# Two more units by four conventional products, the seven-product units in another order, and ScalarE's part of them rewritten, in a one-core graph-network block

## The diff under test

Units 2 and 3 become conventional too, with the blocks in another order. The other 12 units run P6, P2, P5, P7 where P5, P6, P2, P7 stood, with other signs of the sums. GpSimd still forms the sums of weights, now with additions alone; its indirect DMAs start behind the first `Tw` (of unit 4), 6 ahead of each later unit's, so 66 are placed before the last `Tw` and 94 after it, where 91 and 69 were. The sums of squares are read from PSUM by ScalarE instead of VectorE, and ScalarE takes over steps of the features and of the inverse. ScalarE's tables are loaded by hand, one set for the whole stage. Comparisons of keys come in halves.

```diff
-    PLAIN = 2
-    SCAT = 7
+    PLAIN = 4
...
-    CELLS_AT = {1: 0, 4: 1, 5: 2, 9: 3, 12: 4, 13: 5}
+    CELLS_AT = {1: ((0, 0), (0, 1)), 2: ((1, 0),), 3: ((1, 1),), 4: ((2, 0),), 5: ((2, 1),), 6: ((3, 0),),
+                8: ((3, 1),), 9: ((4, 0),), 10: ((4, 1),), 12: ((5, 0),), 13: ((5, 1),)}
+    NORM_AT = {2: 0, 3: 1, 4: 2, 6: 3, 7: 4, 8: 5, 10: 6, 11: 7}
...
+        PLAIN_ORDER = (("C11", BY), ("C21", BZ), ("C12", BX), ("C22", BW))
+        for u in range(1, PLAIN):
+            ORDER += [(u, name) for name, _ in PLAIN_ORDER]
...
             ORDER.append((u, "P1"))
             if u > PLAIN:
                 ORDER += [(u - 1, "P3"), (u - 1, "P4")]
-            ORDER += [(u, "P5"), (u, "P6"), (u, "P2"), (u, "P7")]
+            ORDER += [(u, "P6"), (u, "P2"), (u, "P5"), (u, "P7")]
...
+        def sum_of(u):
+            b = BY if u <= PLAIN else BX
+            return ps[:, b * 512:b * 512 + 1]
...
-            def tw_sums(u):
-                s0 = at["chunk", u, 0] % NR
-                w = raw[:, s0:s0 + 2, :].rearrange("p a (q n) -> p a q n", q=2)
-                for i in range(2):
-                    landed(pool, at["chunk", u, i])
-                if u > PLAIN:
-                    pool.wait_ge(w_lo, split_at(u - 1, "u"))
-                pool.tensor_tensor(Tw[:, 0:3:2, :], w[:, 1, :, :], w[:, :, 0, :], ALU.subtract).then_inc(pool_tw, 1)
-                pool.wait_ge(pool_tw, 2 * nth(u) - 1)
-                pool.tensor_tensor(Tw[:, 1, :], w[:, 1, 1, :], Tw[:, 0, :], ALU.subtract).then_inc(pool_tw, 1)
-                pool.wait_ge(pool_tw, 2 * nth(u))
-                pool.tensor_tensor(Tw[:, 3, :], w[:, 0, 1, :], Tw[:, 1, :], ALU.subtract).then_inc(tw_ok, 1)
+            pool.wait_ge(xf_ok, 7)
+            pool.tensor_tensor(Xf[1][:, :, :], Xf[2][:, :, :], Xf[1][:, :, :], ALU.subtract).then_inc(xf_ok, 1)
             def scatter(c):
                 if c % CPP == 0:
@@ -727,18 +731,33 @@
                     in_=copies[:, c:c + 1], in_offset=None, bounds_check=CELLS - 1, oob_is_err=True,
                     compute_op=ALU.add).then_inc(scattered[c % 2], 16)
-            def scattered_ahead(u):
-                compared = sum(v + (kind(v) == "Q") < u for v in CELLS_AT)
-                return min(SCAT * (u - PLAIN), CPP * compared)
-            tw_sums(PLAIN)
+            def t_sums(u):
+                s0 = at["chunk", u, 0] % NR
+                w = raw[:, s0:s0 + 2, :].rearrange("p a (q n) -> p (a q) n", q=2)
+                for i in range(2):
+                    landed(pool, at["chunk", u, i])
+                if u > PLAIN:
+                    pool.wait_ge(w_lo, split_at(u - 1, "u"))
+                steps(pool.tensor_tensor(Tw[:, 0:4:3, :], w[:, 0:4:3, :],
+                                         w[:, 2:3, :].to_broadcast([P, 2, HK * P]), ALU.add))
+                steps(pool.tensor_tensor(Tw[:, 1, :], Tw[:, 0, :], w[:, 3, :], ALU.add))
+                pool.tensor_tensor(Tw[:, 2, :], Tw[:, 1, :], w[:, 1, :], ALU.add).then_inc(tw_ok, 1)
+            done_by = [0]
+            def scatters(n):
+                for c in range(done_by[0], min(n, ET)):
+                    scatter(c)
+                done_by[0] = n
+            t_sums(PLAIN)
             for u in range(PLAIN + 1, NU):
-                for c in range(scattered_ahead(u - 1), scattered_ahead(u)):
-                    scatter(c)
-                tw_sums(u)
-            for c in range(scattered_ahead(NU - 1), ET):
-                scatter(c)
+                scatters(6 * (u - PLAIN))
+                t_sums(u)
+            scatters(ET)
...
+            def sum_out(u):
+                act.wait_ge(sums_ok, u + 1)
+                if u < NU:
+                    act.activation(sct[:, col(u):col(u) + 1], sum_of(u), ACT.Copy).then_inc(sum_read, 1)
+                else:
+                    act.activation(mw[:, WO_, :], w_sums_of(WO_), ACT.Copy).then_inc(sum_read, 1)
...
             def inverse(p, i):
                 act.wait_ge(feat_ok, 6 * p + 4 + i)
-                steps(act.activation(T1[1][:, :], Qs[:, i, :], ACT.Ln, bias=small[:, :], scale=ksum[:, i:i + 1]))
+                steps(act.activation(T1[0][:, :], Qs[:, i, :], ACT.Identity, bias=small[:, :],
+                                     scale=ksum[:, i:i + 1]))
+                steps(act.activation(T1[1][:, :], T1[0][:, :], ACT.Ln))
                 act.activation(T1[1][:, :], T1[1][:, :], ACT.Exp, scale=-1.0).then_inc(feat_exp, 1)
...
+            act.preload_act_table_set("natural_log_exp_and_others")
...
+                elif name == "P2":
+                    pe.wait_ge(sum_read, u + 2)
...
             for u in range(PLAIN, NU):
                 product(u, "P1")
+                sums(u + 1)
                 if u > PLAIN:
                     product(u - 1, "P3")
-                if u + 1 < NU:
-                    sums(u + 1)
-                else:
-                    sums_wo()
-                if u > PLAIN:
                     product(u - 1, "P4")
-                for name in ("P5", "P6", "P2", "P7"):
+                for name in ("P6", "P2", "P5", "P7"):
...
-                at_u = bank(3)[:, 0:1] if u == 0 else bank(7)[:, 0:3] if u == 1 else sums_at()[:, 0:1]
                 tmp = sct[:, of:of + n]
-                dve.wait_ge(sums_ok, u + 1)
-                if u == PLAIN:
-                    dve.wait_ge(x_free, PLAIN)
-                dve.tensor_scalar(tmp, at_u, 1e-30, None, ALU.max).then_inc(sum_read, 1)
-                dve.wait_ge(sum_read, u + 1)
+                if u < 2:
+                    dve.wait_ge(sums_ok, u + 1)
+                    dve.tensor_scalar(tmp, bank(3)[:, 0:1] if u == 0 else bank(7)[:, 0:3], 1e-30, None,
+                                      ALU.max).then_inc(sum_read, 1)
+                    dve.wait_ge(sum_read, u + 1)
+                else:
+                    dve.wait_ge(sum_read, u + 1)
+                    steps(dve.tensor_scalar(tmp, tmp, 1e-30, None, ALU.max))
...
-                steps(dve.tensor_scalar(T1[i][:, :], T1[i][:, :], 1.0, 1.0, ALU.subtract, ALU.add))
                 row = to_of(u)[:, i, :]
                 if kind(u) == "Q":
-                    dve.scalar_tensor_tensor(row, row, 0.0, T1[i][:, :], ALU.max, ALU.add).then_inc(feat_ok, 1)
-                else:
+                    dve.scalar_tensor_tensor(row, row, 1.0, T1[i][:, :], ALU.max, ALU.add).then_inc(feat_ok, 1)
+                else:
+                    steps(dve.tensor_scalar(T1[i][:, :], T1[i][:, :], 1.0, 1.0, ALU.subtract, ALU.add))
```

More of the change, by code:

```diff
@@ L346, in done @@
             return ORDER.index((u, name)) + 1
-        SPLITS = [(0, "a"), (0, "b"), (1, "a"), (1, "b"), (2, "a"), (2, "t")]
+        SPLITS = []
+        for u in range(PLAIN):
+            SPLITS += [(u, "a"), (u, "b")]
+        SPLITS.append((PLAIN, "a"))
         for u in range(PLAIN, NU):
-            SPLITS += [(u, "u"), (u, "c")]
+            SPLITS += [(u, "t"), (u, "u"), (u, "c")]
             if u + 1 < NU:
-                SPLITS += [(u + 1, "a"), (u + 1, "t")]
+                SPLITS.append((u + 1, "a"))
         def split_at(u, name):
@@ L559, in store_s @@
                 for i, g in enumerate(pair_of(u)):
-                    if i == 0:
+                    if u < PLAIN:
+                        for free in (x_free, y_free, z_free, w_free):
+                            sp.wait_ge(free, u + 1)
+                    elif i == 0:
                         sp.wait_ge(x_free, u + 1)
@@ L575, in _ @@
             for u in range(1, NU):
-                if u >= 4 and u % 4 == 0:
+                if u - 1 in CELLS_AT and CELLS_AT[u - 1][-1][1] == 1 and CELLS_AT[u - 1][-1][0] < 5:
+                    load_keys(CELLS_AT[u - 1][-1][0] + 1)
+                if u % 4 == 0:
                     store_s(u // 4 - 1)
[L578 to L581, removed]
+                if u in NORM_AT:
+                    load_norm(u)
                 if u >= 2:
@@ L679, in _ @@
             pool.wait_ge(xt_free, 5)
-            pool.wait_ge(xs_ok, 3)
-            pool.tensor_tensor(Xf[0][:, :, :], *both(0, 0, 0), ALU.add).then_inc(xf_ok, 1)
+            pool.wait_ge(xs_ok, NT)
+            pool.tensor_tensor(Xf[2][:, :, :], *both(0, 0, 0), ALU.add).then_inc(xf_ok, 1)
             pool.wait_ge(zeros_set, 1)
@@ L690, in _ @@
             pool.wait_ge(xt_free, NT)
[L691 to L694, removed]
+            pool.tensor_tensor(Xf[0][:, :, :], *both(0, 0, HN), ALU.add).then_inc(xf_ok, 1)
+            pool.tensor_tensor(Xf[1][:, :, :], *both(0, HK, HN), ALU.add).then_inc(xf_ok, 1)
@@ L695, in _ @@
             pool.wait_ge(xf_ok, 3)
-            pool.tensor_tensor(Xf[1][:, :, :], Xf[0][:, :, :], Xf[1][:, :, :], ALU.subtract).then_inc(xf_ok, 1)
+            pool.tensor_tensor(Xf[1][:, :, :], Xf[1][:, :, :], Xf[0][:, :, :], ALU.subtract).then_inc(xf_ok, 1)
             pool.wait_ge(xf_ok, 4)
             pool.tensor_tensor(Xf[0][:, :, :], Xf[2][:, :, :], Xf[0][:, :, :], ALU.subtract).then_inc(xf_ok, 1)
```

(232 more changed lines are left out.)

101 lines of the change are left out of this document (62 added, 39 removed).

## What the kernel has to compute

```python
xn = _layernorm(x)                                # x: 1250 x 1024, 20000 edges src -> dst
h   = relu(xn @ Ws0 + mean_neigh(xn) @ Wn0 + b0)  # mean_neigh: segment sum over dst, over degree
gnn = h @ Ws1 + mean_neigh(h) @ Wn1 + b1
Q = elu(xn @ Wq + bq) + 1;  K = elu(xn @ Wk + bk) + 1;  V = xn @ Wv + bv
KV, Ksum = sum(K * V, nodes), sum(K, nodes)
mix = gelu((Q * KV / (Q * Ksum + 1e-6)) @ Wo + bo)
x = x + gnn + mix
x = x + ffn(_layernorm(x))                        # quantised gate, up and down
```

## Where the time went without the edit

| | |
|---|---|
| profiled execution | 1302.04 us, span 1300.1 us |
| granted TensorE clock, mean | 0.944 of full |
| busy PE, DVE, ACT, POOL | 1148.6, 782.3, 476.1, 527.0 us |
| PE 100 to 560 us: waits for ACT passing a bank on (L897) | 28.2 us, 7 times |
| ACT, table loads around Ln and Exp (L936, L937) | 16 of 1.283 us |
| POOL, sums of weights (L712, L714, L716), median | 3.128, 1.930, 1.946 us, 14 times each |
| last `Tw` on POOL | starts at 478.20 us |

### One profiled run, no edit

The page is one execution under the profiler, slowest core; times in us unless marked ns, Lnnn a source line. Parts: engine busy times, 40 slices in busy tenths (PEclk is TensorE's granted clock), DMA queues, the critical chain, the costliest instruction groups (busy, mean ns, idle before and its releaser), DMA issues.

```text
span 1300.1 us, 16508 instructions
## 1 busy us (share of the span) xinstructions
PE 1148.6 (88%) x6719; PEld 674.1 (52%) x6719; DVE 782.3 (60%) x1347; ACT 476.1 (37%) x556; POOL 527.0 (41%) x275
## 2 busy tenths in 40 slices
PE   4876789669887988899993999999999999989978
PEld 4554556446665655444441445544444444459944
DVE  7798557485775787474314674474756516574654
ACT  5456365465565655432230112222311002233540
POOL 3476865887877788447868500000000000000000
PEclk8977889789998988899997999999999999999989
DMA  8613224424422512793362412342222025000005
GB/s 254 249 33 73 51 65 113 89 50 94 95 41 34 144 34 34 244 285 79 58 155 54 167 48 108 131 139 97 81 98 80 17 54 109 1 1 1 2 1 158
DMA packets 156159, 117.71 MB, mean 91 GB/s; under 512 B 93401, under 2 KB 132569, under 8 KB 155058
## 3 DMA queue, kind: packets, MB, share of 16 engines
q1 hardware_dynamic: 86744, 103.41, 25.4%
q0 software_dynamic: 69024, 13.07, 7.7%
q10 hardware_dynamic: 314, 0.16, 0.0%
HBM read 90.13 MB, written 21.41 MB: 86 GB/s over the span
## 4 chain that ended last, share of the span: by engine, by line
PE 50%; DVE 18%; issue 11%; DMA 8%; POOL 8%; ACT 5%; POOLq 0%; ACTq 0%; DVEq 0%
PE ps L1392 18%; PE ps L1308 8%; DMA at_scratch<-copies,cell 8%; PE ps L1424 7%; POOL at_scratch L725 6%; PE ps L1458 6%; PE ps L1498 6%; DVE whl L1603 4%; PE ps L1528 3%; DVE key_b L1643 2%; DVE T1a L1771 2%; ACT whl L825 2%; DVE Qs L1774 1%; DVE AT L1660 1%; DVE dinvb L1708 1%
## 5 line engine op out<-in xcount | busy, mean ns | idle before, releaser
L725 POOL DMA_INDIRECT at_scratch<-copies,cell x160 | 347.1, 2170 | 133.7 <-issue 74.9
L1308 PE MATMUL ps<-XS,whl 128*128 128x313 f16 x1344 | 198.8, 308 | 33.7 <-ACT ps L897 28.2
L1392 PE MATMUL ps<-hb,hT 128*128 128x512 f16 x960 | 207.7, 379 | 1.3 <-DVE hT L2021 1.3
L1308 PE MATMUL ps<-xnT,whl 128*128 128x313 f16 x1008 | 158.1, 317 | 28.4 <-DVE Kb L1726 14.5
L1308 PEld LDWEIGHTS ps<-XS,whl 128*128 128x128 f16 x1344 | 134.7, 101 | 93.1 <-issue 31.6
L1392 PEld LDWEIGHTS ps<-hb,hT 128*128 128x128 f16 x960 | 94.0, 98 | 114.4 <-DVE hT L2021 1.8
L1308 PEld LDWEIGHTS ps<-xnT,whl 128*128 128x128 f16 x1008 | 104.0, 104 | 75.7 <-DVE Kb L1726 15.0
L1392 PE MATMUL ps<-hb,xnT 128*128 128x512 f16 x480 | 107.0, 386 | 19.6 <-DVE P L1987 19.6
L672 POOL PARTITION_ALL_REDUCE ag_fw<-am_fw x9 | 3.2, 354 | 294.9 <-DVE am_fw L1852 294.9
L1392 PE MATMUL ps<-hb,VT 128*128 128x512 f16 x480 | 103.9, 379 | 0.0
L668 POOL PARTITION_ALL_REDUCE ag<-am x5 | 1.8, 350 | 217.0 <-DVE am L2115 217.0
(11 more groups left out here) (278 smaller groups left out, 1641.2 us busy)
## 6 DMA issues: line engine op xcount, KB each, us to landing
raw<-in_L_gnn_W_neigh_dram SPq DMA_DIRECT2D x32, 512.0 KB, 4.5
raw<-in_L_gnn_W_self_dram SPq DMA_DIRECT2D x24, 512.0 KB, 4.7
key_b<-key_scratch SPq DMA_DIRECT2D x8, 1250.0 KB, 6.5
parts<-at_scratch POOLq DMA_DIRECT2D x20, 312.5 KB, 4.2
at_scratch<-zeros POOLq DMA_DIRECT2D x6, 1020.0 KB, 9.9
s_scratch<-Kb SPq DMA_DIRECT2D x8, 625.0 KB, 4.4
x_all<-in_x_dram SPq DMA_DIRECT2D x9, 512.0 KB
x_acc<-in_x_dram SPq DMA_DIRECT2D x9, 512.0 KB
```

The source lines that it names most:

```text
L725: pool.indirect_dma_start(out=at_scr[c % 2][:, :], out_offset=bass.IndirectOffsetOnAxis(ap=cell[:, c:c + 1], axis=0), in_=copies[:, c:c + ...
L1308: mm = pe.matmul(half_of(b)[:, a:c], whl[:, q, wp, k, :], moving(x_op, k, ap, a, c), start=start, stop=(k == HK - 1 and wp == 1), skip_gro ...
L1392: mm = pe.matmul(half_bank(i), stationary[:, vslot(k) if n < 2 else k, ap, t * TP:t * TP + P], hb[:, n % 2, k, wp, :], start=(k == 0 and w ...
```

## On the chip

Run time went up by 1.6%.

The changed kernel took 1321.3 us (median of 2 runs, 1317.48 to 1325.12) where the kernel before took 1300.2 us: a ratio of 1.0158, 95% interval [1.0089, 1.0227]. The profiled execution took 1317.48 us, its span is 1315.6 us, the granted TensorE clock 0.944 as before.

What follows compares the result with a forecast made beforehand. The prediction took GpSimd's chain of 160 indirect DMAs as the bound: 1300 + 14 for its later end - 3 for tables loaded ahead = 1311 us at most, so 1309 us predicted, range 1281 to 1332.

Steps and rivals of the forecast that it cites:

- the chain of indirect DMAs and not TensorE sets the end: In front of the aggregation: GpSimd's 160 indirect DMAs, not the products, set the end; about 603 us follow the last.
- TensorE's stall: TensorE standing still for the edge counts before the aggregation: to grow from 19.6 us to some 75 us.
- The chain's end: Landing of the last indirect DMA: 443 + 208 + 60 = 711 us, 14 us later than before.
- a quiet rate: Behind the last sums of weights: 25 more indirect DMAs at 2.4 us each, 60 us, as loads stay the same.
- The way to a faster time: Units speed up more, last sums of weights end at about 410 us, chain 15 us earlier, time 1282 us.
- table loads ahead of the later stages: Behind the product stage: tables loaded ahead give back 2 or 3 us.
- the sum, 1311: Whole kernel: 1300 + 14 - 3 = 1311 us at most, the likeliest a little under it; 1309 predicted.
- Where the stage's gain comes from: Product stage: about 3.5 us less per unit over 14 units, 49 us, less 7 for added products: some 42 us earlier.
- one table set for Ln and Exp: ScalarE in the product stage: one table set saves sixteen loads of 1.28 us.
- a lighter VectorE: Product stage: with the new order it shortens the waits, within the 3.5 us less per unit; no size of its own.
- the two conventional units: TensorE in the product stage: two new conventional units add a seventh of products, some 3.6 us each, 7 in all.
- What a DMA ahead of the sums is worth: GpSimd in the product stage: no cost given for DMAs ahead of the sums; only those behind priced, 2.4 to 3.0 us.

## Looking back

### Why the prediction was right, and where its terms were off

The main cause of the measured outcome: the time is set by when the last of GpSimd's 160 indirect DMAs (the edge counts) lands, and the change made that 17.0 us later (696.7 to 713.7 us) although it made the product stage 43.7 us shorter. With two units fewer in front of which DMAs are placed, and 6 instead of 7 ahead of each, 94 of the 160 were left behind the last sums of weights where 69 had been. In all eight kernels measured (these two and six variants of them) the span was the landing plus 601.6 to 606.1 us. With 8 instead of 6 ahead of each unit's sums, and nothing else altered, 72 were left behind them, the last landed at 685.1 us, 11.6 sooner than in the kernel before, and the changed kernel took 1292.9 us, 0.57% less than the kernel before (interval 0.36 to 0.78%). So with nearly the old number behind the last sums, the rest of the change is a gain. With 26 of the DMAs left out it took 1260.1 us in one run.

**That the chain of indirect DMAs and not TensorE sets the end** was right. TensorE's stall ahead of the 32nd of the 40 tiles behind the product stage grew from 19.65 to 80.30 us (75 had been said); the faster stage became that stall.

**The chain's end** was put at 711 us: the last sums at 443, 208 us for as many DMAs as before (69), and 60 for 25 more at a quiet rate of 2.4 us each. Measured: 440.1 and then 94 DMAs in 273.6, ending at 713.7. From the end of the last sums to the last landing, the 69 had taken 211.8 us and not 208, which runs from the first of them to the start of the last; the 25 more cost 273.6 - 211.8 = 61.8 us, 2.5 each. The errors of -2.9, 3.8 and 1.8 us nearly cancel. The way to a faster time, with the last sums at 410 us, did not come about; by the same sum the chain would then end at 678 us, 18.7 and not 15 sooner than before.

**The time** of 1321.3 lies in the range of 1281 to 1332; the 1309 was low by 12. The chain accounts for 3 of these. Another 3 were to be won by table loads ahead of the later stages, and no gain of theirs shows: with all tables loaded automatically the rest behind the landing was 601.9 us, the same as with tables by hand (603.4 in the kernel before). Two more were the step from the sum, 1311, down to 1309. The remaining 4 are what the medians (two runs of each kernel) differ by more than the profiled spans do, 5.6 us, less the 1.5 us by which the rest behind the landing was shorter all the same.

**Where the stage's gain comes from** is the step that failed. That its sum, 42 us, came close to the stage's 43.7 and to the last sums' 44.8 was luck. The prediction gave it to one table set for Ln and Exp, to the order and to a lighter VectorE, and nothing to the placement of the DMAs. In the kernel before, 6 per unit instead of 7 alone shortened the stage by 20.5 us, and in the changed kernel 8 instead of 6 lengthened it by 19.2. The tables were worth 17.9 us of the stage, near the sixteen loads of 1.28 us that had been counted: with automatic loads the changed kernel's product stage ended at 508.07 instead of 490.16 us. The order, the lighter VectorE and the two conventional units, whose 48 more matmuls cost TensorE some 6.5 us (an estimate: 24 took 3.23 us from start to start, where 3.6 had been said), were not run by themselves; if the two measured parts added up they would leave about 5 us for all of that, which no run checks.

**What a DMA ahead of the sums is worth** was left out; the prediction priced a DMA at 2.4 to 3.0 us behind the last sums and at nothing ahead of them. GpSimd works in program order here, and a DMA placed ahead of a unit's sums delays those sums, hence the unit and the last sums: 13 fewer ahead brought the last sums 20.7 us sooner, 22 more brought them 21.9 us later. Net, moving one to the front pulled the chain's end in by 28.6 / 22 = 1.3 us, 13.5 / 12 = 1.1 us and 14.7 / 13 = 1.1 us in three comparisons. At that price 25 more behind would cost some 28 to 33 us, an estimate. The change lost 17.0, since its tables give part back: with automatic loads its last DMA landed at 730.1 us, 33.4 later than before (1.3 for each of the 25), and with tables by hand 16.4 sooner than that.

**The strongest rival that was left**, that the chain ends 17.0 us later because it starts 17.0 us later (130.61 instead of 113.59 us), fits the two traces to the tenth and does not hold. First and last start of the 160, us: the kernel before; the same with 6 allowed ahead of each unit instead of 7; the changed kernel; the same with 8 instead of 6.

```profile
L725 POOL DMA_INDIRECT at_scratch<-copies,cell x160: 1981/1993/3207, 113.6 to 693.0; - x160
```

```profile
L725 POOL DMA_INDIRECT at_scratch<-copies,cell x160: 1981/1993/3274, 113.6 to 707.5; - x160
```

```profile
L729 POOL DMA_INDIRECT at_scratch<-copies,cell x160: 1982/1993/4282, 130.6 to 710.0; - x160
```

```profile
L729 POOL DMA_INDIRECT at_scratch<-copies,cell x160: 1981/1993/4204, 130.0 to 681.4; - x160
```

With the start unmoved the old kernel's chain ended 14.7 us later, and with the late start kept the changed kernel's ended 28.6 sooner. With the first six DMAs started at 107.60 us the changed kernel took 1330.2 us and was slower still (the sums behind them came later, too). The equality is three terms that cancel over the 579.4 us from the first DMA to the last, the same in both kernels: 39.2 us more wait of GpSimd for VectorE to free the sums' buffer (64.5 against 25.3), 18.0 us less summing, since two units need none, and about 21 us less for the DMAs themselves (2.81 us each instead of 2.94).

**Table loads on an engine that looks half idle.** ScalarE was busy 195 of the 320 us between 170 and 490 us after the change, yet 20.5 us of loads lengthened the stage by 17.9. That other engines wait for what stands behind the load in its queue is the likely reason; the chain of waits was not followed. The Trainium skill, "ScalarE: Activation LUTs", section "What ACT_TABLE_LOAD costs", states about 1283 ns for a load whatever the set, and a drain of about 1380 ns with it, 2.66 us for a switch. The trace agrees on the load, 1283 ns in each of the 16 inside the inverses, but shows no drain: a load starts 0.02 us behind the end of the ACTIVATE before it (242.46 + 1.43 and 243.91 us), the next ACTIVATE starts 1.29 us after the load starts, and the measurement decides. The same page, section "Table sets: the hidden batching unit", states that one set holds both Ln and Exp; the changed kernel with automatic loads has two loads per inverse all the same, and with that set loaded by hand none.

### What to carry to other kernels

When two chains meet, price a change by what it does to the one that comes last, and follow the saving of the other into the stall where it ends up. Work that fills gaps in an in-order queue (here 160 small DMAs between sums) has a price on both sides: behind the last urgent piece it costs its full rate, ahead of it it delays the urgent pieces, and the best number must be found again whenever the stage around it gets faster or loses units. Check a coincidence of two equal shifts in kernels where only one of them moved.

### What the runs showed of the hardware that was not expected

The rate behind the last sums hardly depends on when these end (440 to 485 us): 2.91 to 3.14 us per indirect DMA in all eight kernels, although GpSimd is busy with one for only 1.99 us in the median. After the change, 12 went out in the 50 us in which the DMA engines were 0.91 busy, and 23 in each of the three stretches of 52 to 60 us behind.

GpSimd's sums are not of one length. The same first sum of 128x1024 took 2.362 us in the median with 6 DMAs ahead of it and 3.130 us with 8:

```profile
L742 POOL TENSOR_TENSOR Tw<-raw x12: 2343/2362/3572, 123.2 to 433.1; 128x1024 f32<-128x1024 f32 x12
```

```profile
L742 POOL TENSOR_TENSOR Tw<-raw x12: 2347/3130/3566, 122.6 to 454.3; 128x1024 f32<-128x1024 f32 x12
```

The traces order them by what came just before. In four kernels (the old one, the old one with 6 allowed ahead, the changed one, and that one with 8 ahead) the 26 first sums that began right after a wait for VectorE took 2.34 to 2.82 us. Of 22 that began without such a wait 20 took 3.03 to 3.17 us (2.48 and 2.82 the other two), and the very first of each kernel 3.57. Fewer DMAs ahead mean more such waits, hence the two medians. What makes a sum without the wait longer was not isolated and stays open.
